# Attention transposes interleaved with the value matmuls, and the relative-position rows built inside the loop

## The edit

Two things change inside the loop over pairs. The transposes now go by column group, head 0 and then head 1 of each group, and the eight value matmuls that read a group follow it at once, waiting for the two copies of that group. The row build is made a function: tiles 0 and 1 are built ahead of the loop over query tiles, and tile i+2 in step i, behind the copies and value matmuls of tile i-1 and ahead of the squares of tile i.

```diff
-        for tt in range(NT):
+        def pe_build(tt):
             slot = tt % 2
             base = PET + slot * 576
...
             pe_dma_tok[(pair, tt)] = tok
+
+        pe_build(0)
+        pe_build(1)
...
-                for hh in range(2):
-                    for gg in range(4):
-                        gi = hh * 4 + gg
-                        bank = ps[4 + gi % 2]
-                        if gi >= 2:
-                            pk = gi - 2
-                            key = (j, pk // 4, pk % 4)
+                mm = None
+                for gg in range(4):
+                    for hh in range(2):
+                        sgi = gg * 2 + hh
+                        bank = ps[4 + sgi % 2]
+                        sp = sgi - 2
+                        if sp >= 0:
+                            key = (j, sp % 2, sp // 2)
                         else:
-                            key = (j - 1, (6 + gi) // 4, (6 + gi) % 4)
+                            key = (j - 1, (6 + sgi) % 2, (6 + sgi) // 2)
...
-                        eng = "scalar" if gi % 2 == 0 else "vector"
+                        eng = "scalar" if sgi % 2 == 0 else "vector"
...
-                mm = None
-                for kc in range(16):
-                    for hh in range(2):
-                        w2 = []
-                        if kc == 0 and hh == 0:
-                            w2 = [vg_ready, ev1_tok.get(j - 1),
-                                  tev_tok[(j, 1, 2)], tev_tok[(j, 1, 3)],
-                                  ev2_tok.get(j - 1), ev3_tok.get(j - 1)]
...
+                    for kc in range(gg * 4, gg * 4 + 4):
+                        for hh in range(2):
+                            w2 = []
+                            if kc == 0 and hh == 0:
+                                w2 = [vg_ready, ev1_tok.get(j - 1),
+                                      ev2_tok.get(j - 1), ev3_tok.get(j - 1)]
+                            if kc % 4 == 0 and hh == 0:
+                                w2 += [tev_tok[(j, 0, gg)], tev_tok[(j, 1, gg)]]
...
                 av_tok[j] = mm
...
+            if i + 2 < NT:
+                pe_build(i + 2)
```

More of the change, by code:

```diff
@@ new lines, in build @@
+                    for kc in range(gg * 4, gg * 4 + 4):
[6 more added lines that the diff above has]
+                                w2 += [tev_tok[(j, 0, gg)], tev_tok[(j, 1, gg)]]
+                            vofs = VG + kc * 256 + (2 * (pair % 2) + hh) * 64
+                            bank = ps[6 + hh]
+                            po = (bank[0:64, 128:256] if hh == 0
+                                  else bank[64:128, 128:256])
+                            mm = P.c("tensor", (lambda e, po=po, vofs=vofs,
+                                     hh=hh, kc=kc: e.matmul(
+                                po, B[:, vofs:vofs + 64],
+                                B[:, TTB + hh * 2048 + kc * 128:
+                                  TTB + hh * 2048 + (kc + 1) * 128],
+                                start=(kc == 0), stop=(kc == 15),
+                                tile_position=(0, hh * 64),
+                                skip_group_check=True)),
+                                waits=tuple(w for w in w2 if w))
```

## The program it belongs to

```python
# x: (8, 2048, 1024); 16 heads of 64; K_REL = 16
xn = layernorm(x)
q, k, v = split_heads(xn @ Wa.T + ba)
pos = arange(s)
rp = clip(pos[None, :] - pos[:, None], -16, 16) + 16
scores = q @ k.T + einsum('bhqd,qkd->bhqk', q, rel_emb[rp])
t = relu(scores / sqrt(64) + sn_bias) ** 2
attn = t / (t.sum(-1, keepdims=True) + 1e-8)
x = x + (attn @ v).merge_heads() @ Wo.T + bo
x = x + layernorm(x) @ (ternary(W) * scale).T
```

## Where the time went without the edit

| what | value |
|---|---|
| time, median of 3 runs (lowest to highest) | 4805.67 us (4732.65 to 4807.7) |
| profiled execution, its own time | 4732.75 us |
| span of the profiled execution, slowest core | 4731.2 us |
| TensorE busy / VectorE busy / ScalarE busy | 65% / 38% / 29% |
| mean granted TensorE clock, as a share of full | 0.80 |
| chain that ended last | PE 52%, DVE 25%, issue 9%, ACT 7%, DMA 6% |
| one head's share of a row build, L450 / L454 / L456, mean of one | 390 / 202 / 397 ns |
| write of a built row tile to DRAM, issue to landing | 2.6 us |

### One profiled run, no edit

One profiled execution on the slowest core, in us unless ns is written; L12 is line 12 of the kernel. 1 busy time (PEld: TensorE's weight loads), 2 busy tenths in 40 slices (PEclk: granted clock), 3 DMA queues, 4 the chain that ended last, 5 costly groups with the idle time before them and its releaser, 6 DMA issues.

```text
span 4731.2 us, 58778 instructions; the slowest of 8 cores (4719.6 to 4731.2 us)
## 1 busy us (share of the span) xinstructions
PE 3075.8 (65%) x21126; PEld 1950.1 (41%) x21126; DVE 1818.0 (38%) x4115; ACT 1387.4 (29%) x2710; POOL 101.7 (2%) x148
## 2 busy tenths in 40 slices
PE   1467775778677847785776677857767765555366
PEld 1244443445444434454454445544444442222122
DVE  4315533552255245512552454135524543333411
ACT  2223324331333243313332433043333331222000
POOL 0000000000000000000000000000000000000000
PEclk9977886888778868897888688978877887777577
DMA  1110001000100010001000100010010002221200
GB/s 54 36 53 12 13 5 66 13 11 3 55 13 11 5 67 13 9 2 57 13 11 21 52 12 8 2 59 12 10 36 20 13 20 71 71 71 54 76 36 36
DMA packets 103587, 142.06 MB, mean 30 GB/s; under 512 B 8964, under 2 KB 78725, under 8 KB 103302
## 3 DMA queue, kind: packets, MB, share of 16 engines
q1 hardware_dynamic: 72326, 83.74, 6.0%
q0 software_dynamic: 12544, 46.15, 2.5%
q10 hardware_dynamic: 18432, 8.40, 0.6%
HBM read 83.73 MB, written 54.53 MB: 29 GB/s over the span
## 4 chain that ended last, share of the span: by engine, by line
PE 52%; DVE 25%; issue 9%; ACT 7%; DMA 6%; DVEq 1%; SPq 0%; ACTq 0%; POOL 0%; POOLq 0%
PE ps L630 15%; PE ps L658 10%; PE ps L349 7%; DVE arnC L683 6%; PE ps L521 5%; DVE arnB L81 4%; PE ps L387 4%; DVE arnC L569 3%; PE ps L886 3%; DMA pedram<-arnC 2%; PE ps L758 2%; DMA arnC<-wot 2%; PE ps L593 1%; DMA arnC<-wat 1%; PE ps L912 1%
## 5 line engine op out<-in xcount | busy, mean ns | idle before, releaser
L521 PE MATMUL ps<-arnB 64*128 64x512 bf16 x3072 | 570.9, 431 | 495.4 <-ACT arnC L561 304.9
L630 PE MATMUL ps<-ids,arnC 128*128 128x128 f32 x4096 | 831.7, 359 | 72.6 <-DVE arnB L81 45.7
L630 PEld LDWEIGHTS ps<-ids,arnC 128*128 128x128 f32 x4096 | 637.5, 187 | 266.8 <-issue 264.1
L81 DVE COPY arnB<-ps 128x512 f32<-128x512 f32 x512 | 354.1, 692 | 563.6 <-PE ps L630 563.6
L658 PE MATMUL ps<-arnB 128*64 128x128 f32 x8192 | 475.4, 274 | 121.1 <-DVE arnB L81 121.1
L521 PEld LDWEIGHTS ps<-arnB 64*128 64x128 bf16 x3072 | 205.9, 101 | 796.8 <-issue 701.8
L82 ACT COPY arnB<-ps 128x512 f32<-128x512 f32 x512 | 300.3, 586 | 781.4 <-PE ps L630 781.4
L658 PEld LDWEIGHTS ps<-arnB 128*64 128x64 f32 x8192 | 448.3, 137 | 147.9 <-issue 147.9
L561 ACT ACTIVATE arnC<-ps,arnC 128x512 f32<-128x512 f32 (+4 forms) x576 | 337.8, 609 | 582.9 <-PE ps L521 582.8
L569 DVE TENSOR_SCALAR arnC<-ps,arnC 128x512 f32<-128x512 f32 (+4 forms) x576 | 363.7, 650 | 255.6 <-PE ps L521 252.3
L349 PE MATMUL ps<-arnAh,wspl 128*128 128x512 bf16 x1024 | 315.0, 390 | 13.0 <-DVE wspl L173 8.7
(11 more groups left out here) (93 smaller groups left out, 2694.2 us busy)
## 6 DMA issues: line engine op xcount, KB each, us to landing
pedram<-arnC POOLq DMA_DIRECT2D x128, 288.0 KB, 2.6
arnC<-pedram SPq DMA_DIRECT2D x112, 160.0 KB, 2.3
arnC<-x SPq DMA_DIRECT2D x32, 512.0 KB, 3.3
arnC<-wot SPq DMA_DIRECT2D x32, 512.0 KB, 5.1
arnC<-wat SPq DMA_DIRECT2D x16, 512.0 KB, 4.8
ctxd<-arnC ACTq DMA_DIRECT2D x128, 64.0 KB, 1.6
arnC<-ctxd SPq DMA_DIRECT2D x32, 256.0 KB, 4.2
arnC<-wft SPq DMA_DIRECT2D x16, 512.0 KB, 3.4
```

The costliest lines, as they stand in the source:

```text
L81: return e.tensor_copy(out=out, in_=in_)
L521: i=i, qo=qo, ko=ko, ti=ti: e.matmul(bank[:, 0:512], Bb[:, qo + i * 128: qo + (i + 1) * 128][hh * 64:(hh + 1) * 64, :], Bb[:, ko + b * 512 ...
L630: hh=hh, ckn=ckn: e.transpose(bank[:, u * 128:(u + 1) * 128], C[:, RB + jr + hh * 2048 + ckn * 128: RB + jr + hh * 2048 + (ckn + 1) * 128] ...
```

## On the chip

Run time went up by 7.8%.

The changed kernel is slower: 5119.66 us in the median of 10 runs (lowest 5111.16) against 4771.74 us for the kernel before (lowest 4732.65); the ratio is 1.0782, with a 95% interval of 1.0736 to 1.0828. (Of a program on eight cores some executions run with one die, or both, at a lower granted clock and take longer; the ratio leaves them out, which is why it isn't the quotient of the medians.)

The account below looks back on a forecast made before the run. TensorE's order was taken to set the pace in the query-tile loop, with VectorE's squares and ReLU between. 4733 - 170 + 270 = 4833 us, stated as 4840 because earlier runs reach 4808; range 4710 to 4980 us.

Parts of the forecast that it names:

- Saved at the heads: Head of each pair: with two tiles built ahead, the 21.14 us scores wait nearly goes, 170 us saved over 8 pairs.
- Builds inside the steps free: Steps of the query-tile loop: row builds, about 1.5 us of ScalarE each, fall while VectorE squares, priced at nothing.
- Three more waits of 0.95 us a step: TensorE before value matmuls: each of four groups waits for its copy, three waits more, 2.85 us a step.
- The waits of the transposes for a free PSUM bank: Inside the transposes: bank waits of 72.6 us, or 0.57 us a step, go away.
- The 0.2 us that I took off for faster transposes: Transposes of a step: later ones would be past the slow first stretch, so 2.3 us became 2.1 us.
- The value matmuls left at their old cost: Value matmuls in the steps: the sum gave their own busy time no added cost, only waits around them.
- side remark: Interleaved transposes and value matmuls: the clock could stay low in the broken-up stretch, giving 5000 us or more.
- strongest counter-case: Interleaved steps: full clock comes earlier, steps grow 0.8 us, time near 4670 us; faster by over 2% had chance 0.12.

## Afterwards

### Why the prediction was wrong

The forecast was 4840 us in a range of 4710 to 4980, as the sum of the 4733 us of before and two parts: 170 us saved at the heads of the pairs and 270 us lost in the steps of the loop over query tiles. The kernel took 5119.66 us in the median and 5111.16 us at the lowest. The direction held, on a chance of 0.46 against 0.42 for no change; the loss in the steps was twice as large as forecast, 528 us.

**The main cause.** Since each group of value matmuls now follows its own transposes, TensorE stops four times in a step, instead of once, for a copy that begins only when its last transposes end, and those gaps also hold its granted clock at 0.50 through a large part of the step. With the order of transposes and value matmuls put back and the row builds left in the loop, the kernel took 4569.06 us at the lowest, 0.9671 of the time before: the interleaving costs some 540 us by itself. The stretch from a step's first transpose to its last value matmul, called the stage here, took 11.72 us before and 15.64 us after.

**Saved at the heads: right.** I had said that ScalarE's 16 row builds hold up the scores for some 21 us a pair, 170 us in all. The time from the last relative-embedding matmul to the first transpose fell from 34.9 to 14.2 us, 166 us over 8 pairs. With the builds moved and nothing else the lowest run was 164 us shorter than before.

**Builds inside the steps free: right.** I had priced the row builds at nothing once they stand in the steps. With the builds moved alone a step took 20.72 us, against 20.73 us before.

**Three more waits of 0.95 us a step: right.** I had counted one full wait for a copy in each of four groups where there was one a step. The wait of the value matmuls went from 121.1 to 483.8 us, which is 2.83 us a step (362.7 / 128); forecast 2.85. The waits of the transposes for a free PSUM bank, 0.57 us a step, went to zero, as forecast. The 0.2 us that I took off for faster transposes didn't come: they were busy 831.7 us before and 826.0 us after.

**The value matmuls left at their old cost: the step that failed.** The forecast counted only the gaps around them and kept them at the 3.71 us a step of the old order. They went from 475.4 to 745.4 us busy, 2.1 us a step and 270 us in all, as much as the whole loss that was forecast. Of the bursts of 16 records 1568 in 4096 ran wholly at 0.50, the level of 1.2 GHz, taking 1.98 us instead of 1.09; on the slowest core, from which the 745.4 us are, it was 210 of 512, so 210 x 0.89 = 187 us. The other 83 us are that a burst by itself takes 1.09 us, and four of them 4.36 us, where one of 64 records took 3.71 us: 0.65 us x 128. The terms add up: 362.7 + 270.0 - 72.6 - 5.7 = 554 us between the slowest cores of the two traces, less 27 us by which bursts and the transposes behind them now overlap, is the 527 us by which their stages grew (11.73 to 15.85 us a step).

**The clock named, and not counted.** The forecast gave as a side remark that the clock could stay low in the broken-up stretch, with 5000 us or more, and as its strongest counter-case that value matmuls among the transposes bring full clock earlier. (That counter-case was put at 0.8 us a step, 105 us; by the whole-run rows it is 2.3 - 1.4 = 0.9 us, 115 us. Nothing hangs on it.) The trace of before had the evidence for the side remark: in nearly every step the clock fell to 0.50 in the scores and came back 2.7 to 5.7 us into the transposes, with waits of only 0.30 and 0.18 us among them in a step read closely. The change put a gap of 0.94 us behind the first 1.9 us of them, and the clock came back 5.9 to 15.9 us into the stage. With four useless transposes in each gap the kernel took 4944.57 us in place of 5111.16 or more, though TensorE did more work and at full clock a group took the same 3.06 us; cores 4 to 7 spanned 4905.9 us in the median instead of 5096.3, and the clock came back after 2.9 to 5.9 us. With four transposes of the next group put ahead of each group's value matmuls, so that part of each copy is hidden, the stage fell to 12.48 us and the same cores spanned 4680.0 us.

The Trainium skill, page "TensorE: Matmul & The Clock Gate", section "A second HAM failure mode: psum-queue depth-cycling", describes a kernel whose TensorE "micro-idles between MM groups frequently enough" that its clock swings between the two levels. That kernel is another one, with bf16 matmuls of 512 columns. The trace of the changed kernel agrees: gaps of 0.94 us between the groups, both levels in nearly every step, and a granted clock of 0.726 in the stage. The kernel before swings between the levels in every step too; what the gaps changed is how much of the stage runs at the low one.

### What to carry to other kernels

Before a producer and its consumer are interleaved on one engine, look at what stands between them on another: here each hand-over needs a copy of 0.69 us that the engine can't run past, and it was hidden only as long as other work of the same kind came behind it; interleave with a lag, or not at all. With a lag of one PSUM bank, the only one that was run, two waits of 0.51 us and one of 0.94 us a step were left, and the cores read spanned 4680.0 us against 4561.9 without interleaving; a longer lag wasn't run. Price a new gap on TensorE twice, once for itself and once for the clock: take the duration of the following matmuls at 0.50 from the trace, look at what TensorE did before its clock rose, and ask whether the change breaks that up. And judge the two halves of a change apart: moving the row builds alone brought the kernel to 0.9671 of its time, and that gain was buried under the other half.

### What the runs showed of the hardware

Useless work made the kernel faster: 16 added transposes a step took the stretch from a step's first transpose to its last value matmul from 15.64 to 14.14 us, since the granted clock in it rose from 0.726 to 0.828. Transposes lift TensorE's clock: between the scores and the first value matmul of the old order there is nothing else, and in all of the 1012 steps of 1024 in which the clock was 0.50 at the first of them it was 1.00 before the first value matmul. The Trainium skill, page "TensorE: Matmul & The Clock Gate", section "Part 4: PE-mode transpose", says of transposes that full clock "doesn't engage" with them, as they don't count as busy in the same way; for these transposes of 128 x 128 f32 the measurement says otherwise, and it decides.

The swing isn't the same in every step: of the bursts of value matmuls in the changed kernel 1568 ran wholly at the low level, 2525 at the full one, and that stretch took anything from about 13.9 to 18.2 us (5th to 95th percentile), where before the change the same bounds were 11.3 and 12.2 us.
